# Two expert layers around an attention: four row buffers, logits by token, one-pass counts and 128-slot one-hots

**Profiler page.** One profiled execution on the slowest core, in us unless ns is written; L12 is line 12 of the kernel. 1 busy time (PEld: TensorE's weight loads), 2 busy tenths in 40 slices (PEclk: granted clock), 3 DMA queues, 4 the chain that ended last, 5 costly groups with the idle time before them and its releaser, 6 DMA issues. The chain is left out here.

```text
span 2053.5 us, 35937 instructions
## 1 busy us (share of the span) xinstructions
PE 1919.4 (93%) x12476; PEld 1698.7 (83%) x12476; DVE 1424.7 (69%) x3036; ACT 775.8 (38%) x1356; POOL 444.1 (22%) x353
## 2 busy tenths in 40 slices
PE   5999999999999995799999995999999999999996
PEld 4888888888888884699999984787888888888885
DVE  6675767767677673778777656676676777767773
ACT  6333433333333331344444435433333333333331
POOL 0001132322323233011111110000132232332322
PEclk9999999999999997899999997999999999999998
DMA  7423344444444433734544405522444344443531
GB/s 232 109 38 66 109 123 115 117 116 108 123 114 116 116 86 77 183 98 136 145 132 123 115 28 181 152 32 55 109 114 121 105 124 116 113 120 104 124 108 21
DMA packets 154366, 227.09 MB, mean 111 GB/s; under 512 B 23892, under 2 KB 102292, under 8 KB 154004
## 3 DMA queue, kind: packets, MB, share of 16 engines
q1 hardware_dynamic: 120804, 182.51, 29.8%
q0 software_dynamic: 33024, 43.01, 12.1%
q10 hardware_dynamic: 432, 0.20, 0.1%
HBM read 170.09 MB, written 63.44 MB: 114 GB/s over the span
## 5 line engine op out<-in xcount | busy, mean ns | idle before, releaser
L117 PE MATMUL f_bank<-f_xth,f_w_part 128*128 128x512 f32 x2560 | 869.7, 399 | 0.0
L117 PEld LDWEIGHTS f_bank<-f_xth,f_w_part 128*128 128x128 f32 x2560 | 481.2, 188 | 97.8
L117 PEld LDWEIGHTS f_bank<-f_w_part,f_h_part 128*128 128x128 f32 x3840 | 503.0, 189 | 45.9 <-ACT f_xn_or_y L1106 10.4
L117 PE MATMUL f_bank<-f_w_part,f_h_part 128*128 128x256 f32 x3840 | 516.5, 284 | 12.1 <-DVE f_h_part L390 7.7
L117 PE MATMUL f_bank<-f_xtl,f_w_part 128*128 128x512 f32 x1280 | 502.6, 393 | 0.0
L367 ACT ACTIVATE f_x_or_hidden<-f_bank 128x512 f32<-128x512 f32 x320 | 191.9, 600 | 678.3 <-PE f_bank L117 678.3
L374 DVE TENSOR_TENSOR f_x_or_hidden<-f_x_or_hidden,f_bank 128x512 f32<-128x512 f32 x320 | 219.0, 684 | 296.0 <-ACT f_x_or_hidden L367 167.1
L117 PEld LDWEIGHTS f_bank<-f_xtl,f_w_part 128*128 128x128 f32 x1280 | 240.8, 188 | 37.4
L941 DVE TENSOR_TENSOR f_w_part<-f_w_raw,f_w_part 128x768 fp32r<-128x768 f32 x248 | 236.0, 952 | 36.7 <-ACT f_w_part L899 36.6
L390 DVE TENSOR_TENSOR f_h_part<-f_x_or_hidden,f_h_part 128x512 fp32r<-128x512 f32 x320 | 221.4, 692 | 29.8 <-ACT f_h_part L383 14.0
L899 ACT ACTIVATE f_w_part<-f_w_raw 128x768 fp32r<-128x768 f32 x248 | 209.1, 844 | 0.0
(11 more groups left out here) (205 smaller groups left out, 1932.2 us busy)
## 6 DMA issues: line engine op xcount, KB each, us to landing
f_w_raw<-in_expert_w SPq DMA_DIRECT2D x248, 384.0 KB, 3.0
at_k_stack<-k_rows SPq DMA_DIRECT2D x189, 64.0 KB, 2.6
at_q_stack<-q_rows SPq DMA_DIRECT2D x21, 512.0 KB, 7.5
table<-f_xn_or_y SPq DMA_DIRECT2D x16, 512.0 KB, 4.2
q_rows<-at_q_part SPq DMA_DIRECT2D x32, 256.0 KB, 2.6
k_rows<-at_k_part SPq DMA_DIRECT2D x32, 256.0 KB, 8.7
f_x_or_hidden<-in_x SPq DMA_DIRECT2D x8, 512.0 KB, 6.7
x_after_ffn<-f_xn_or_y POOLq DMA_DIRECT2D x8, 512.0 KB, 5.9
```

The source lines that it names most:

```text
L117: ins = pe.matmul(out, lhs[a], rhs[b], start=first and n == 0, stop=last and n == 2, skip_group_check=True)
```

**Timings so far.**

| quantity | value |
|---|---|
| median time | 2056.37 us |
| profiled execution: its own time, its span | 2055.59 us, 2053.5 us |
| mean granted TensorE clock | 0.977 of full speed |
| TensorE matmul busy, whole span | 1919.4 us (93%) |
| VectorE, ScalarE, GpSimd busy | 69%, 38%, 22% |
| first preparation: TensorE busy in 10 to 60 us | 36.0 of 50 us |
| second preparation: TensorE busy in 1240 to 1270 us, clock | 9.5 of 30 us, 0.79 then 0.50 |
| experts, 240 to 740 us: TensorE, VectorE busy | 500.0, 363.9 of 500 us |
| TensorE waiting for VectorE at L667, L672, L662, whole span | 3.3, 1.8, 0.4 us |

**Task.**

```python
x = x + 0.5 * ffn(layernorm(x))      # 4096 tokens of 256, float32
x = x + attention(layernorm(x))      # 16 heads, chunks of 128
x = x + 0.5 * ffn(layernorm(x))      # the same weights again

def ffn(x):                          # E = 16 experts, I = 1024, shared I = 512
    logits = flat_x @ gate_w.T                            # 4096 x 16
    scores = softmax(logits, axis=-1).T
    topk_weight, topk_idx = top_k(scores, C)              # C = 4096 * 2 / 16 = 512 tokens an expert
    xg = flat_x[topk_idx]
    h = gelu(xg @ Wg.T) * (xg @ Wu.T)
    eo = (h @ Wd.T) * topk_weight[..., None]
    flat_out = zeros.at[topk_idx].add(eo)
    shared = (gelu(x @ Sg.T) * (x @ Su.T)) @ Sd.T
    return flat_out + shared
```

**Patch.** The normalised rows get four buffers, the two new ones being the gather buffers of the experts; the epsilon goes into the square root's bias, and the refinement of the root takes four steps and not five. The first block is loaded in four pieces. The logits have the tokens as the stationary operand, so that they come out by token, and the copy and the turn of them go. The counts are float32r, with two equal columns. One-hots have 128 slots, the codes 4 columns and not 8, and the placement goes. The ranking steps of TensorE come after the down matmuls of a unit.

```diff
-HALF = P // 2
-COLS = CAP // HALF
+COLS = CAP // P
 # PrepareNorm
-        dve.wait_ge(self.mv_done, b + 1)
-        dve.tensor_scalar(self.ve[s][:], self.mv[s][:, :, 1], EPS, None, ALU.add).then_inc(self.var_ready, 1)
...
+        act.wait_ge(self.mv_done, b + 1)
+        act.activation(self.sd[b % 2][:], self.mv[b % 2][:, :, 1], ACT.Sqrt, bias=self.eps[:]).then_inc(self.std_ready, 1)
...
-                 lambda: dve.tensor_tensor(r1, r0, r0, ALU.mult),
-                 lambda: dve.tensor_tensor(r2, r1, self.ve[s][:], ALU.mult),
-                 lambda: dve.tensor_scalar(r1, r2, -0.5, 1.5, ALU.mult, ALU.add),
-                 lambda: dve.tensor_tensor(r2, r0, r1, ALU.mult)]
+                 lambda: dve.scalar_tensor_tensor(r1, r0, -0.5, r0, ALU.mult, ALU.mult),
+                 lambda: dve.scalar_tensor_tensor(r2, self.mv[s][:, :, 1], EPS, r1, ALU.add, ALU.mult),
+                 lambda: dve.scalar_tensor_tensor(r2, r2, 1.5, r0, ALU.add, ALU.mult)]
 # Finder
-        wide = [P, self.PIECE, HALF]
+        wide = [P, self.PIECE, P]
...
-            ins = pe.matmul(bank[0:HALF, 0:2 * COLS], self.r.ONEHOT[:, t, :],
+            ins = pe.matmul(bank[:, 0:2 * COLS], self.r.ONEHOT[:, t, :],
...
-    def copy(self, dve, n, bank):
...
-    def place(self, pe, n, bank):
...
-        pe.matmul(bank[:, HALF:HALF + COLS], self.con["ident"][0:HALF, :], half[0], start=True, stop=False)
-        pe.matmul(bank[:, HALF:HALF + COLS], self.con["upper"], half[1], start=False, stop=True).then_inc(self.placed, 1)
...
+        found = bank[:, 0:2 * COLS].rearrange("p (c v) -> p c v", v=2)
+        dve.tensor_copy(self.r.ROW[:], found[:, :, 0]).then_inc(self.hit, 1)
+        dve.wait_ge(self.hit, 2 * (n + 1))
+        dve.scalar_tensor_tensor(self.r.IDX[q][:], found[:, :, 1], float(P), self.r.ROW[:], ALU.mult,
...
 # ffn_prepare
-    XN = p.XN
+    XN = p.XN + [x[:, :, 0:D] for x in r.XG]
-    G = [m.sb(f"gate_part{s}", [P, DC, P], F32R) for s in range(2)]
+    G = [m.sb(f"gate_part{s}", [P, DC, E], F32R) for s in range(2)]
...
-        sp.dma_start(X[0][:], x_v[:, rows(0), :]).then_inc(x_loaded[0], 16)
+        for t in range(TPB):
+            sp.dma_start(X[0][:, t, :], x_v[:, t, :]).then_inc(x_tile[t], 16)
...
-            sp.dma_start(tab[:, rows(b), 0:D], XN[b % 2][:]).then_inc(xn_stored[b % 2], 16)
+            sp.dma_start(tab[:, rows(b), 0:D], XN[b % 4][:, :, :]).then_inc(xn_stored[b % 4], 16)
...
-        gc.step(dve.memset(G[0][:].bitcast(F32), 0.0))
-        gc.step(dve.memset(G[1][:].bitcast(F32), 0.0))
...
 # ScalarE
-                at_least(act, xn_stored[b % 2], 16 * ((b + 2) // 2))
-                at_least(act, xt_ready, b + 1)
+                at_least(act, xn_stored[(b + 2) % 4], 16 * ((b + 2) // 4))
+                at_least(act, xt_ready, b - 1)
+                if b == -1:
+                    high(0)
                 nm.apply(act, b + 2)
...
-            if 0 <= b + 1 < NB:
+            if 0 <= b + 1 < NB and b >= 0:
                 high(b + 1)
-            if b > 0:
-                logits(b - 1)
...
 # TensorE
         def logits(b):
             pe.wait_ge(lo_ready, DC * (b + 1))
...
-            for c in range(DC):
-                last = split3(pe, LP[b % 2][:], [G[k][:, c, :] for k in range(2)],
-                              [block_of(x, c, b) for x in (r.XTH, r.XTL)], c == 0, c == DC - 1)
...
-        def logits_turn(b):
...
+                for c in range(DC):
+                    last = split3(pe, LP[b % 2][:, t * E:(t + 1) * E],
+                                  [block_of(x, c, b)[:, t * P:(t + 1) * P] for x in (r.XTH, r.XTL)],
+                                  [G[k][:, c, :] for k in range(2)], t == 0 and c == 0,
+                                  t == TPB - 1 and c == DC - 1)
+            last.then_inc(lt_ready, 1)
...
 # ffn_shared_and_route
-            pe.matmul(RP[1][:, 0:1], con["same"], CNT[:], start=True, stop=True).then_inc(count_ready, 1)
+            pe.matmul(RP[1][:, 0:2], SAME[:], CNT[:].broadcast_to([P, 2]), start=True, stop=True).then_inc(count_ready, 1)
...
-                p.shared_up(pe, n, lambda: step(k))
+                p.shared_up(pe, n, (lambda: step(0)) if k == 0 else None)
...
             if n > 1:
                 p.shared_down(pe, n - 1)
+            if k > 0:
+                step(k)
...
-            if k in (4, 5):
-                for c in range(2, 5) if k == 4 else range(5, COLS):
-                    rc.step(dve.scalar_tensor_tensor(COL[:], RANK, float(c * HALF + 1), COL[:], ALU.is_ge, ALU.add))
+            if k == 4:
+                for c in range(2, COLS):
+                    rc.step(dve.scalar_tensor_tensor(COL[:], RANK, float(c * P + 1), COL[:], ALU.is_ge, ALU.add))
```

More of the change, by code:

```diff
@@ L219, in __init__ @@
         self.mv = [m.sb(f"meanvar{s}", [P, TPB, 2]) for s in range(2)]
-        self.ve = [m.sb(f"vareps{s}", [P, TPB]) for s in range(2)]
+        self.eps = m.sb("epsilon", [P, 1])
         self.sd = [m.sb(f"std{s}", [P, TPB]) for s in range(2)]
@@ L223, in __init__ @@
         self.shift = [m.sb(f"shift{s}", [P, TPB]) for s in range(2)]
-        self.stats_done, self.mv_done, self.var_ready, self.std_ready, self.steps, self.shift_ready, self.xn_ready = (
-            m.sem(n) for n in ("stats_done", "mv_done", "var_ready", "std_ready", "scale_steps", "shift_ready",
+        self.stats_done, self.mv_done, self.eps_ready, self.std_ready, self.steps, self.shift_ready, self.xn_ready = (
+            m.sem(n) for n in ("stats_done", "mv_done", "eps_ready", "std_ready", "scale_steps", "shift_ready",
                                "xn_ready"))
@@ L240, in variance @@
         ins.then_inc(self.mv_done, 1)
-        dve.wait_ge(self.mv_done, b + 1)
-        dve.tensor_scalar(self.ve[s][:], self.mv[s][:, :, 1], EPS, None, ALU.add).then_inc(self.var_ready, 1)
     def root(self, act, b):
-        act.wait_ge(self.var_ready, b + 1)
-        act.activation(self.sd[b % 2][:], self.ve[b % 2][:], ACT.Sqrt).then_inc(self.std_ready, 1)
+        if first(b):
+            act.wait_ge(self.eps_ready, 1)
+        act.wait_ge(self.mv_done, b + 1)
+        act.activation(self.sd[b % 2][:], self.mv[b % 2][:, :, 1], ACT.Sqrt, bias=self.eps[:]).then_inc(self.std_ready, 1)
     def scale(self, dve, b, between):
@@ L270, in apply @@
         for t in range(TPB):
-            act.activation(self.XN[s][:, t, :], self.X[b % len(self.X)][:, t, :], ACT.Identity,
+            act.activation(self.XN[b % len(self.XN)][:, t, :], self.X[b % len(self.X)][:, t, :], ACT.Identity,
                            bias=self.shift[s][:, t:t + 1],
@@ L284, in __init__ @@
         self.con, self.r = con, r
-        self.made, self.hit, self.found, self.copied, self.placed, self.read, self.idx_ready = (
-            m.sem(n) for n in ("onehot_made", "code_hit", "found", "found_copied", "placed", "placed_read", "idx_ready"))
+        self.made, self.hit, self.found, self.idx_ready = (
+            m.sem(n) for n in ("onehot_made", "code_hit", "found", "idx_ready"))
     def code(self, dve, x, n):
@@ L294, in code @@
                           ALU.is_equal).then_inc(self.hit, 1)
-        dve.wait_ge(self.hit, n + 1)
+        dve.wait_ge(self.hit, 2 * n + 1)
         dve.tensor_tensor(self.r.CODE[:, :, :, 0], self.r.HIT[:], self.con["row"].unsqueeze(2).broadcast_to(wide),
@@ L312, in find, with index @@
         for t in range(NT):
-            ins = pe.matmul(bank[0:HALF, 0:2 * COLS], self.r.ONEHOT[:, t, :],
+            ins = pe.matmul(bank[:, 0:2 * COLS], self.r.ONEHOT[:, t, :],
                             self.r.CODE[:, t, :, :].rearrange("p k v -> p (k v)"), start=t == 0, stop=t == NT - 1)
         ins.then_inc(self.found, 1)
-    def copy(self, dve, n, bank):
+    def index(self, dve, n, bank, q):
         dve.wait_ge(self.found, n + 1)
-        at_least(dve, self.placed, n)
-        dve.tensor_copy(self.r.FOUND[:].rearrange("p h c v -> p c h v"),
-                        bank[0:HALF, 0:2 * COLS].rearrange("p (c h v) -> p c h v", h=2, v=2)).then_inc(self.copied, 1)
-    def place(self, pe, n, bank):
-        pe.wait_ge(self.copied, n + 1)
-        half = [self.r.FOUND[:, h].rearrange("p c v -> p (c v)") for h in range(2)]
-        pe.matmul(bank[:, HALF:HALF + COLS], self.con["ident"][0:HALF, :], half[0], start=True, stop=False)
-        pe.matmul(bank[:, HALF:HALF + COLS], self.con["upper"], half[1], start=False, stop=True).then_inc(self.placed, 1)
[L331 to L335, removed]
+        found = bank[:, 0:2 * COLS].rearrange("p (c v) -> p c v", v=2)
+        dve.tensor_copy(self.r.ROW[:], found[:, :, 0]).then_inc(self.hit, 1)
+        dve.wait_ge(self.hit, 2 * (n + 1))
+        dve.scalar_tensor_tensor(self.r.IDX[q][:], found[:, :, 1], float(P), self.r.ROW[:], ALU.mult,
                                  ALU.add).then_inc(self.idx_ready, 1)
@@ L405, in ffn_prepare @@
     X = [p.AREA[:, s, :].rearrange("p (t d) -> p t d", d=D) for s in range(4)]
-    XN = p.XN
+    XN = p.XN + [x[:, :, 0:D] for x in r.XG]
```

(113 more changed lines are left out.)

**Outcome.** New time over old: 1.0083, so slower.

The changed kernel takes 2073.45 us (four runs, 2072.41 to 2076.33) against 2056.85 us of the kernel before (median of four runs): slower by a ratio of 1.0083, interval 1.0066 to 1.0100. Forecast were 2025 us. The profiled execution after has a span of 2070.5 us.

A forecast was written before the change was run, and what follows sets the result against it. The prediction took TensorE to bound the expert stage, and loads, VectorE, ScalarE and the store to bound the preparation. Gains of 12 + 4 + 4 + 11 = 31 us gave 2025 us, range 2008 to 2046.

The forecast's parts named there:

- 12 us to be won in the two preparations: Both layers' preparation: four buffers, smaller norm steps and logits by token together were to save 6 us a layer, 12 in all.
- a narrow matmul at 0.13 us, 3 us a block: Preparation: 24 weight loads a block were to cost 3 us, against some 2 for 6 wide matmuls and 4 turns.
- only in the last blocks: Preparation: of the dearer logits by token, 3 us a block against some 2, the last blocks were to lie on the path.
- The 6.5 us wait for the store: Preparation: the third block's rows wait 6.5 us for the first block's store to free its buffer; four buffers remove that.
- the next limit: Preparation: once the store wait is gone, VectorE's work was to set the pace, so not all the time comes back.
- The counts: Search: one record in place of two was to halve the 0.12 us a count, over 62 counts, 4 us.
- the search for indices dearer by 0.4 us an expert: Experts: loading 128 columns instead of 64 for each of 32 matmuls was to cost 0.4 us more an expert.
- 0.35: Experts: 0.75 us saved by dropping the place matmuls, less 0.4 us for dearer loads; net 0.35 us, 32 times, 11 us.
- fits in its idle time if barely: Experts: one-hots growing from 683 ns to 1.2 us, some 2 us of VectorE an expert, barely fit the first two units.
- the waits of the ranking steps: Ranking: TensorE's waits, 5.5 us in all, were to mostly vanish as the steps come later, saving 4 us.
- the 31 of the sum: Whole kernel: total forecast gain of 31 us, from preparation 12, search 4, ranking waits 4 and experts 11.
- The prediction's way to slower: Experts: 128-column loads cost twice, +1.2 us, and one-hots make TensorE wait 1 us an expert; 2082 us; chance of slower 0.05.

**Why the prediction was wrong.**

**The main cause: the logits by token.** The prediction expected 12 us to be won in the two preparations; 14.5 and 20.5 us were lost there. With the logits taken back and everything else of the change left in, the kernel took 2029.35 us, 44.1 us less than the changed one; put alone into the kernel before, they cost 46.7 us. The prediction priced a narrow matmul at 0.13 us, 3 us a block, from rows of the expert stage, where the clock was at its full 2.4 GHz. In the second preparation 24 of them took 4.92 us, 0.205 us each, at the 1.2 GHz level, and the turns of a block 1.82 us more. TensorE, which had idled there, became the limit: 6.74 us a block, where ScalarE needs some 4.4 us with the wide logits. That price is the step that failed, and with it the assumption that TensorE's added work lies on the path only in the last blocks: it lay there in every block.

**The clock, which the prediction left out.** In the second preparation of the kernel before, TensorE was busy without a gap from its first 512-column logits at 1267.6 us, and the clock rose to the full level at 1273 us; afterwards TensorE was busy 9.83 of 14 us and the level stayed. In the changed kernel TensorE was busy without a gap with 16-column logits and turns from 1270.7 us, and the clock rose at 1321 us, some 5 us into the wide matmuls of the next stage. When TensorE was given other work beforehand, so that the logits met the full level, twelve of them took 0.11 us each, and 1.4 us after their start the clock was at half again, for 48 us. By these figures a block at the full level would have been some 2.7 us of logits (24 x 0.11) and 0.9 us of turns (0.87 us for the eight in the kernel before, at the full level), less than ScalarE's 4.4 us. This is an estimate, as no run held the full level through the logits; so it is shown that the logits by token lose the time, and only estimated that they would not have at the full clock. In the changed kernel TensorE was busy for 20.0 of 20 us, at 0.50. The Trainium skill says in "TensorE: Matmul & The Clock Gate" (section "Why this matters for your kernels") that TensorE should be kept busy without a break to have the full clock. By this trace, being busy wasn't enough here.

**The four buffers.** The 6.5 us wait for the store did go, as forecast. But with the logits put back only 6.0 us were won in the first preparation (59.1 to 53.1) and 2.1 us in the second (55.7 to 53.6 from the attention's last store), 8.1 and not 12. There ScalarE took over as the pace, busy 10.00 of 10 us in mid-preparation, and a table load of 1.28 us, which the prediction did not count, came onto its chain: it began behind the first statistics of the second preparation, at 1258.3 us in the changed kernel, and before the change at 1249.4 us, while the first block was being loaded. VectorE, which the prediction named as the next limit, was close behind with 9.74 of 10 us.

**The counts.** Forecast were 4 us for both layers, from half of the 0.12 us that a count showed on the chain. With the logits put back the search fell from 85.8 to 82.1 us a layer, 7.4 us for both, and the chain shows some 0.01 us a count: nearly all of the 0.12 us went, not half. In the changed kernel nothing of the gain is seen (86.0 us). Its clock is at half for the first 5 us of the search in both layers, which by an estimate accounts for 2.5 us of the 3.9 us a layer; the rest isn't explained.

**The experts and the ranking.** The prediction had the search for indices dearer by 0.4 us an expert with 128 columns to load; it became cheaper, 1.18 to 0.96 us, or 37 ns (18.9 us/512) to 30 ns (15.3 us/512) a load and matmul. The record of a load alone went from 113 to 96 ns; as the moving columns were halved too, from 16 to 8, no run has the loads apart. The Trainium skill tells in "TensorE: Matmul & The Clock Gate" (section "Weight-path perf modes") of a fast weight load, which is on when there are 128 weights and the type isn't FP32. The trace fits that, with the shorter load of 128 bf16 columns, but doesn't show whether the mode was on. With the placement gone the search saves 0.97 us an expert and not 0.35, or 31 us for 32. But "fits in its idle time if barely" was wrong: two one-hots of 1.22 us in each of the first two units came ahead of the product that TensorE needs, and TensorE's waits for the hidden parts rose from 7.7 to 30.3 us, 0.7 us an expert. One one-hot a unit in four units, the same work, brought them to 8.7 us and the kernel to 2048.12 us, 25.3 us less. From the first scaling of the experts' outputs to the last the second layer won 2.8 us (545.8 to 543.0), where 5.5 us a layer were forecast; with the one-hots spread it was 16.1 us. From the scan that begins the ranking to the last scaling 7.6 us were won (650.8 to 643.2); the other 4.8 us of them lie ahead of the first scaling, with the ranking and the first lists: the waits of the ranking steps, 5.5 us for both layers, are gone, as forecast.

Without the logits the change wins 27.8 us, close to the 31 of the sum, but that is luck in part: the four buffers and the experts gave less than forecast, the counts and the stretch of the ranking more. The prediction's way to slower, dear 128-column loads and waits of 1 us an expert for VectorE, had the waits nearly right, and still wasn't what made the kernel slower.

**What to carry to other kernels.**

A price for a TensorE instruction holds at the clock of the row that it was read from: look at the granted clock of the stretch where the instruction will run. In this kernel many narrow matmuls in place of a few wide ones went with a clock of 0.50 for the whole stretch and 5 us beyond, with TensorE busy throughout, so look at the clock and not at the busy share alone. When an operation of an engine off the critical path grows, ask less for its share of the stage than for what waits behind it in the unit where it stands; the same work spread over more units can be free.

**What wasn't expected of the hardware.**

With six more 512-column matmuls a block among the 24 narrow ones and 8 turns, and TensorE busy all of the time from 1300 to 1340 us, the clock was at 0.50. In the kernel before, with six wide ones and no narrow ones, it rose, and stayed at the full level with TensorE busy 9.83 of 14 us. Why the one has the full level and the other not couldn't be told from these runs. And a load of twice the bf16 columns was shorter: 96 against 113 ns, or 30 against 37 ns with its matmul, whose moving columns were halved.
